# Attention over a user's history on Trainium2: fourteen weight columns on ScalarE, folds from chunk 2, a bank handed out later, the mask in three loads, and the last chunk's broadcasts in float32

## The chip, the cores and the metric

The kernel runs on all 8 cores of one Trainium2 chip, each with its own share of the batch and no traffic between them. The metric is the device time of the slowest core in microseconds (us). A core has a matrix engine (PE, TensorE), a vector engine (DVE), a scalar engine (ACT), a general engine (POOL, GpSimd) and SyncE (SP), which issues most of the transfers. Each runs its own program in order, and they wait for each other by semaphores.

## The reference, cut to what matters

```python
q = broadcast_to(query[:, None, :], keys.shape)              # 2048 x 200 x 128
att = concatenate([q, keys, q - keys, q * keys], axis=-1)    # 4*128
h1 = relu(einsum('bsk,kh->bsh', att, W1) + b1)               # 64
h2 = relu(einsum('bsh,hg->bsg', h1, W2) + b2)                # 64
scores = (einsum('bsg,go->bso', h2, W3) + b3)[..., 0]        # 2048 x 200
scores = where(mask == 0, -1e9, scores)
weights = softmax(scores, axis=-1)
output = einsum('bs,bsd->bd', weights, keys)                 # 2048 x 128
```

## The kernel before, in words

Each core has 256 batch rows, in 16 chunks of 16 rows. The keys of a chunk, 128 dimensions by 16 x 200 positions in float32, stand in one of seven places of `ring`, which SP loads in order; the first three chunks come in pieces.

Layer 1 is folded into one matmul per batch row: the part of W1 that works on the keys, on the difference and on the product is made into one 128x64 matrix per row, `we[:, r, :] = w4 * q[r] + w_key`, and the query's own part becomes the bias of the relu. DVE makes the matrices of rows 0 to 127: 16 rows singly (L625), then 14 blocks of 8 rows, each a product (L632) and a sum (L640). Both read tiles that stand in PSUM bank 3 (`w_key_ps`, `w4_ps`). POOL makes those of rows 128 to 255 column by column (L330), 64 columns in slices between its other work (`SLICES`).

PE goes through steps t. A step has layer 1 of 8 rows (L534, float32), in every second step layer 3 of a chunk (L573), and layer 2 of the step before (L546). ACT has the relus (L425, L435). Layer 3 of chunk n is in step 2n + 3 (`l3_step`).

The softmax of a chunk is: DVE copies the scores under the mask (L679) and takes the negated maximum (L683), ACT the exponential with its sum (L444), DVE the reciprocal (L686). So that the weighted sum over keys can run with 128 dimensions on the partitions, each row's 200 probabilities and its reciprocal are broadcast over partitions by PE (L590). As that is done in bf16, POOL first splits the float32 values into three bf16 parts that stand one below the other (`split_parts`, L340 to L351), and the selecting matrix `sel` adds the three up.

A unit is two rows; a chunk has eight units, broadcast in bursts of two, four bursts in two steps, `BURST`. A step has two places for a burst (`units_at(t, place)`). DVE multiplies each broadcast row with its keys and sums it (L699). Two kinds of unit are taken off it. Of a folded unit (`FOLDED`) ACT copies the broadcast out (L474), POOL multiplies and halves it twice (L369 to L381), and DVE sums a short rest (L707). Of a helped unit (`HELPED`) ACT copies the broadcast (L457), POOL multiplies (L360), and ACT sums each of the two rows (L465).

The four banks `ps_b0` to `ps_b3` are handed out in turn to scores and units (`bank_plan`), longest unused first; from step 33 on there are two more. Before it writes, PE waits until the former use is read (`free_bank`); the first use of bank 3 waits for all 14 blocks of weights. The order of DVE's work is written out: in every place first the softmax operations due, then the units' sums, then the rest of a fold, then the blocks of weights that `later` lists for it. The table `later` is read by place, which is 2t or 2t + 1.

The same order holds on ACT (L478 to L499): relus of layer 1, copies, exponential, relus of layer 2, then the helped units' copies and sums.

## Time and profile before

| | us |
|---|---|
| median of the runs shown (137.25 to 138.33) | 137.79 |
| the profiled execution | 138.18 |
| span of its slowest core (core 0) | 136.6 |
| shortest span of a core (core 4) | 132.7 |
| PE busy on core 0, of the span | 114.8 (84%) |
| DVE busy | 121.7 (89%) |
| ACT busy | 96.4 (71%) |
| POOL busy | 98.6 (72%) |

The chain that ended last gives PE 63% and DVE 22% of the span. Layer 1 (L534) has 29% of it, layer 2 (L546) 15% and the broadcasts (L590) 12%. The keys are 27 MB per core, and their transfers keep the DMA engines busy almost fully until about 50 us and end at about 99 us. PE is the busiest engine of the middle, DVE of the first 30 and of the last 20 us. PE's granted clock, by the page, is full but for a stretch around 32 us and the last 8 us.

### The profile page before, as it was taken

The page shows a single profiled execution, that of the slowest core. Times are in us where ns is not written, and L with a number is a line of the kernel's source. Part 1 is how long each engine was busy: PE and PEld are TensorE (multiplying, and loading weights), DVE is VectorE, ACT ScalarE, POOL GpSimd, SP SyncE. Part 2 cuts the span into 40 slices and gives each one's busy share as a digit, 9 for nine tenths or more (in the row PEclk, how much of TensorE's full clock was granted, in tenths as well). Part 3 has the DMA queues.
Part 4 walks back from the last instruction along what each step waited for, and adds up shares of the span by engine and source line. Part 5 has one row for each costly group of instructions (what it writes and reads, how often), then busy time and mean ns, then how long its engine had stood idle before and what let it go on. Part 6 is the DMA issues. An engine that isn't in the chain of part 4 may idle for free.

```text
span 136.6 us, 5639 instructions; the slowest of 8 cores (132.7 to 136.6 us)
## 1 busy us (share of the span) xinstructions
PE 114.8 (84%) x1547; PEld 65.2 (48%) x1547; DVE 121.7 (89%) x567; ACT 96.4 (71%) x256; POOL 98.6 (72%) x204
## 2 busy tenths in 40 slices
PE   4689586849999999999999999699999999875050
PEld 1144453425655555555556555455565656432010
DVE  1799999999779898989799999789998999999984
ACT  0246581936759595989898988698898989864282
POOL 7799998694958787618586868583868585878860
PEclk9999999996899999999999999999999999999655
DMA  3999999999999998949393959574900000000000
GB/s 76 190 287 317 306 360 355 343 321 341 241 150 348 389 356 278 345 152 348 140 363 123 377 165 367 161 326 124 368 18 7 0 5 5 5 0 0 2 5 22
DMA packets 3822, 27.62 MB, mean 202 GB/s; under 512 B 624, under 2 KB 880, under 8 KB 2080
## 3 DMA queue, kind: packets, MB, share of 16 engines
q1 hardware_dynamic: 3648, 27.22, 60.3%
q8 instruction: 14, 0.23, 0.8%
q14 instruction: 16, 0.13, 0.3%
q10 hardware_dynamic: 144, 0.04, 0.1%
HBM read 27.13 MB, written 0.13 MB: 199 GB/s over the span
## 4 chain that ended last, share of the span: by engine, by line
PE 63%; DVE 22%; issue 10%; DMA 2%; DVEq 1%
PE ps L534 29%; PE ps L546 15%; PE ps_b L590 12%; PE ps_b L573 7%; DVE junk L699 7%; DVE we L632 6%; DVE w_sb L661 3%; DMA par<-params 2%; DVE we L625 2%; DVE we L640 2%; DVE sc L679 1%; PE ps L590 0%; DVEq L698 0%; DVE ps_b L617 0%; DVE nmax L683 0%
## 5 line engine op out<-in xcount | busy, mean ns | idle before, releaser
L699 DVE SCALAR_TENSOR_TENSOR junk<-ring,ps_b 128x200 f32<-128x200 f32 x220 | 80.4, 423 | 3.0 <-PE ps_b L590 2.8
L534 PE MATMUL ps<-ring,we 128*64 128x200 f32 x512 | 54.0, 353 | 3.8 <-DMA ring<-keys 3.0
L425 ACT ACTIVATE h<-ps,bias 128x200 f32<-128x200 f32 x128 | 45.3, 430 | 7.6 <-PE ps L534 6.8
L534 PEld LDWEIGHTS ps<-ring,we 128*64 128x64 f32 x512 | 36.3, 142 | 17.1 <-issue 12.6
L435 ACT ACTIVATE h<-ps,par 128x400 f32<-128x400 f32 x64 | 34.6, 598 | 1.9 <-PE ps L546 1.8
L546 PE MATMUL ps<-h,par 64*64 64x400 f32 x256 | 31.9, 509 | 1.9 <-ACT h L435 1.8
L590 PE MATMUL ps_b<-parts,sel 64*64 64x201 bf16 x492 | 24.7, 263 | 8.1 <-DVE junk L699 4.3
L330 POOL TENSOR_SCALAR we<-par,w_key 128x128 f32<-128x128 f32 x64 | 29.6, 562 | 0.0
L590 PEld LDWEIGHTS ps_b<-parts,sel 64*64 64x64 bf16 x492 | 11.6, 107 | 31.8 <-issue 31.6
L340 POOL TENSOR_SCALAR high<-pr,par 128x201 bf16<-128x201 f32 x16 | 7.0, 437 | 18.1 <-DVE pr L686 18.1
L699 DVE DVE_READ_ACCUMULATOR junk<-ring,ps_b 128x1 f32 x220 | 18.2, 83 | 0.0
L444 ACT ACTIVATE pr<-sc,nmax 128x200 f32<-128x200 f32 x16 | 7.4, 463 | 14.6 <-DVE nmax L683 14.6
L573 PE MATMUL ps_b<-h,w_sb 128*32 128x200 f32 x240 | 13.3, 339 | 0.0
L546 PEld LDWEIGHTS ps<-h,par 64*64 64x64 f32 x256 | 10.0, 135 | 5.3 <-issue 4.9
L351 POOL TENSOR_TENSOR parts<-rest,middle 128x201 bf16<-128x201 f32 x16 | 9.1, 570 | 3.2 <-PE ps_b L590 2.1
L343 POOL TENSOR_TENSOR rest<-pr,high 128x201 f32<-128x201 f32 x16 | 9.1, 570 | 2.4
L369 POOL TENSOR_TENSOR fold_prod<-fold_prob,ring 128x400 f32<-128x400 f32 x10 | 9.6, 965 | 0.0
L632 DVE TENSOR_TENSOR we<-par,ps_b 128x512 f32<-128x512 f32 x14 | 9.4, 678 | 0.0
L640 DVE TENSOR_TENSOR we<-we,ps_b 128x512 f32<-128x512 f32 x14 | 9.4, 678 | 0.0
L345 POOL TENSOR_SCALAR middle<-rest,par 128x201 bf16<-128x201 f32 x16 | 7.0, 437 | 2.8 <-POOL rest L343 2.8
L573 PEld LDWEIGHTS ps_b<-h,w_sb 128*32 128x32 f32 x240 | 6.3, 109 | 5.5 <-issue 4.4
L679 DVE COPY_PREDICATED sc<-mask_sb,ps_b 128x200 f32<-128x200 int32 x15 | 5.7, 383 | 3.1 <-PE ps_b L573 2.6
(43 smaller groups left out, 78.3 us busy)
## 6 DMA issues: line engine op xcount, KB each, us to landing
ring<-keys SPq DMA_DIRECT2D x13, 1600.0 KB, 8.9
ring<-keys SPq DMA_DIRECT2D x4, 800.0 KB, 13.3
ring<-keys SPq DMA_DIRECT2D x4, 400.0 KB, 7.2
mask_sb<-mask SPq DMA_DIRECT2D x4, 121.9 KB
par<-params SPq DMA_DIRECT2D x1, 256.0 KB, 3.3
out<-out_t SPq DMA_DIRECT2D x2, 64.0 KB, 5.1
mask_sb<-mask SPq DMA_DIRECT2D x4, 28.1 KB
par<-params ACTq DMA_DIRECT2D x1, 37.0 KB, 3.4
```

The source lines that it names most:

```text
L330: ins = nc.gpsimd.tensor_scalar(we[:, WE_ROWS:, h], q_t[:, WE_ROWS:], w4[:, h:h + 1], w_key[:, h:h + 1], ALU.mult, ALU.add)
L343: nc.gpsimd.tensor_tensor(rest[:, :], pr[:, b, :], high[:, :], ALU.add).then_inc(split, 1)
L369: nc.gpsimd.tensor_tensor(fold_prod[:, :, :], fold_prob[:, x % 2, :, 0:S], keys_of_unit, ALU.mult).then_inc(fold_multiplied, 1)
L425: ins = nc.scalar.activation(h1[:, t % 2, j, u * S:(u + 1) * S], ps_1[k % 2][:, u * S:(u + 1) * S], ACT.Relu, bias=bias1[:, 2 * k + u:2 * ...
L435: nc.scalar.activation(h2[:, n % 2, t % 2, half, :], ps_2[half][:, 0:QT], ACT.Relu, bias=par[:, B2_AT:B2_AT + 1]).then_inc(relu2_done, 1)
L534: mm = pe.matmul(ps_1[k % 2][half * H:(half + 1) * H, u * S:(u + 1) * S], we[:, r, :], ring[:, n % RING, i * S:(i + 1) * S], start=True, s ...
L546: mm = pe.matmul(ps_2[half][j * H:(j + 1) * H, 0:QT], w2[half * H:(half + 1) * H, :], h1[half * H:(half + 1) * H, t % 2, j, :], start=True ...
L573: mm = pe.matmul(bank[32 * q:32 * (q + 1), 0:S], w3_sb[:, u, :], h2[:, n % 2, q // 2, q % 2, u * S:(u + 1) * S], start=u == 0, stop=u == 1)
L590: mm = pe.matmul(ps_b[BANK["unit", k][0]][half * H:(half + 1) * H, j * SC:(j + 1) * SC], sel[pair, q % 2, 2 * u + j, :], parts[pair, n % 2 ...
L632: nc.vector.tensor_tensor(we[:, r:r + WE_BLOCK, :], q_t[:, r:r + WE_BLOCK].unsqueeze(2).to_broadcast([P, WE_BLOCK, H]), w4_ps.unsqueeze(1) ...
L640: nc.vector.tensor_tensor(we[:, r:r + WE_BLOCK, :], we[:, r:r + WE_BLOCK, :], w_key_ps.unsqueeze(1).to_broadcast([P, WE_BLOCK, H]), ALU.ad ...
L699: nc.vector.scalar_tensor_tensor(out=junk[:, m % JUNK, :], in0=ring[:, n % RING, i * S:(i + 1) * S], scalar=bank[:, j * SC + S:(j + 1) * S ...
```

## The change

- The first work of ACT is now columns 50 to 57 of the weights for rows 128 to 255, and behind steps 0, 1 and 2 it makes two more each; POOL makes 50 columns, in slices that end at 32, 40, 47 and 50.
- Units 16 and 24 (the first of chunks 2 and 3) are folded too.
- Bank 3 is not handed out before step 6. DVE's blocks 9 to 13 stand one in each of the places 7 to 11.
- The mask is loaded in three parts (chunks 0 to 2, 3 to 7, 8 to 15), the first behind the fifth piece of keys, the others ahead of chunks 4 and 6.
- The last chunk is not split: PE broadcasts `pr` in float32 with `sel_last`, a float32 matrix that DVE clears at the start and ACT fills with four copies. Both it and the scale are negated, so the two signs cancel in the product.
- Units 124 and 126 join the helped ones.

```diff
-MASK_AFTER, MASK_FIRST = 5, 3
+MASK_AFTER = 4
+MASK_LOADS = [(0, 3), (3, 8), (8, 16)]
+MASK_AT = {1: 4, 2: 6}
...
-SLICES = (34, 42, 50, 57, 64)
+WE_BANK_FREE = 6
+POOL_H = 50
+ACT_H = {-1: (50, 58), 0: (58, 60), 1: (60, 62), 2: (62, 64)}
+SLICES = (32, 40, 47, 50)
...
-HELPED = [112, 114, 120, 122]
-FOLDED = [8 * n for n in range(4, 14)]
+HELPED = [112, 114, 120, 122, 124, 126]
+FOLDED = [8 * n for n in range(2, 14)]
...
-    plan, last = {}, {bank: None for bank in range(BANKS)}
+    plan, last = {}, {bank: None for bank in range(BANKS - 1)}
...
     for t in range(LAST_STEP):
+        if t == WE_BANK_FREE:
+            last = {BANKS - 1: None, **last}
         if t == NSTEP + 1:
...
             for n in range(PIECES[-1][0] + 1, NCH):
-                if n == RING - 1:
-                    load_mask(1, MASK_FIRST, NCH)
+                for part, at in MASK_AT.items():
+                    if n == at:
+                        load_mask(part)
...
                 if n == NCH - 1:
                     products(HELPED[0])
-                split_parts(n)
+                if n < NCH - 1:
+                    split_parts(n)
...
+            def columns(h0, h1):
+                for h in range(h0, h1):
+                    ins = nc.scalar.activation(we[:, WE_ROWS:, h], q_t[:, WE_ROWS:], ACT.Identity,
+                                               scale=w4[:, h:h + 1], bias=w_key[:, h:h + 1])
+                if h1 == H:
+                    ins.then_inc(act_slice, 1)
+
+            act.wait_ge(w1_ready, 2)
+            columns(*ACT_H[-1])
             act.wait_ge(params_loaded, 16)
+            act.wait_ge(sel_last_cleared, 1)
+            for q in range(QUADS):
+
+                rows = slice(32 * q, 32 * (q + 1))
+                nc.scalar.activation(sel_last[rows, q % 2, :, :],
+                                     par[rows, SEL_AT:SEL_AT + R4].unsqueeze(2).to_broadcast([32, R4, H]), ACT.Copy,
+                                     scale=par[rows, IS2_AT:IS2_AT + 1]).then_inc(sel_last_ready, 1)
...
                 for k in helped_at(t, 0):
                     help_sum(k)
+                if t in ACT_H:
+                    columns(*ACT_H[t])
...
-                    pe.wait_ge(parts_ready, UNITS[k][0] + 1)
+                    if UNITS[k][0] < NCH - 1:
+                        pe.wait_ge(parts_ready, UNITS[k][0] + 1)
+                    else:
+                        pe.wait_ge(sel_last_ready, QUADS)
+                        pe.wait_ge(rinv_ready, NCH)
                     free_bank("unit", k)
...
+                        chosen, source = (sel, parts) if n < NCH - 1 else (sel_last, pr)
                         for half in range(2):
                             mm = pe.matmul(ps_b[BANK["unit", k][0]][half * H:(half + 1) * H, j * SC:(j + 1) * SC],
-                                           sel[pair, q % 2, 2 * u + j, :], parts[pair, n % 2, :],
+                                           chosen[pair, q % 2, 2 * u + j, :], source[pair, n % 2, :],
                                            start=True, stop=True)
...
             nc.vector.memset(warm[:, :], 0.0).then_inc(warm_ready, 1)
+            nc.vector.memset(sel_last[:, :, :, :], 0.0).then_inc(sel_last_cleared, 1)
...
-            later = {6: [8], 7: [9, 10], 8: [11], 9: [12, 13]}
+            later = {6: [8], 7: [9], 8: [10], 9: [11], 10: [12], 11: [13]}
```

DVE's program around step 5, whose two places are 10 and 11. L632 and L640 are the product and the sum of a block of weights, L679, L683 and L686 the softmax of chunk 1, L699 the sums of units, two rows each. Before:

```order
L632 TENSOR_TENSOR we<-par,ps_b 128x512
L640 TENSOR_TENSOR we<-we,ps_b 128x512 x2
L679 COPY_PREDICATED sc<-mask_sb,ps_b 128x200
L699 SCALAR_TENSOR_TENSOR junk,out_t<-ring,ps_b 128x200 x2
L683 TENSOR_REDUCE nmax<-sc 128x1
L699 SCALAR_TENSOR_TENSOR junk,out_t<-ring,ps_b 128x200 x2
L686 RECIPROCAL pr<-rsum 128x1
L699 SCALAR_TENSOR_TENSOR junk,out_t<-ring,ps_b 128x200 x12
```

The same place of the changed kernel, where the lines are L671, L679 (now the sum of a block), L719, L723, L726 and L739:

```order
L679 TENSOR_TENSOR we<-we,ps_b 128x512
L719 COPY_PREDICATED sc<-mask_sb,ps_b 128x200
L739 SCALAR_TENSOR_TENSOR junk,out_t<-ring,ps_b 128x200 x2
L723 TENSOR_REDUCE nmax<-sc 128x1
L739 SCALAR_TENSOR_TENSOR junk,out_t<-ring,ps_b 128x200 x2
L671 TENSOR_TENSOR we<-par,ps_b 128x512
L679 TENSOR_TENSOR we<-we,ps_b 128x512
L726 RECIPROCAL pr<-rsum 128x1
L739 SCALAR_TENSOR_TENSOR junk,out_t<-ring,ps_b 128x200 x4
L679 TENSOR_TENSOR we<-we,ps_b 128x512
L739 SCALAR_TENSOR_TENSOR junk,out_t<-ring,ps_b 128x200 x8
```

Three block operations that stood ahead of the mask of chunk 1 now stand behind the sums of units 1 and 3, and the first use of bank 3 is unit 4, behind the last of them.

ACT's program at its end, from the copy of the second helped unit (114) on; L457 is the copy and L465 the sum of one row. Before:

```order
L457 COPY fold_prob<-ps_b 128x402
L465 ACTIVATE h,out_t<-h,fold_prob 128x200 x4
L457 COPY fold_prob<-ps_b 128x402 x2
L465 ACTIVATE h,out_t<-h,fold_prob 128x200 x4
L168 UNCONDITIONAL_BRANCH
```

And in the changed kernel, where these are L487 and L495:

```order
L487 COPY fold_prob<-ps_b 128x402
L495 ACTIVATE h,out_t<-h,fold_prob 128x200 x4
L487 COPY fold_prob<-ps_b 128x402 x2
L495 ACTIVATE h,out_t<-h,fold_prob 128x200 x2
L487 COPY fold_prob<-ps 128x402
L495 ACTIVATE h,out_t<-h,fold_prob 128x200 x2
L487 COPY fold_prob<-ps_b 128x402
L495 ACTIVATE h,out_t<-h,fold_prob 128x200 x4
L175 UNCONDITIONAL_BRANCH
```

Behind the sums of unit 120 there are now the copy of 124, the sums of 122, the copy of 126, and the sums of 124 and 126, in this order.

## Rows read from the trace of the kernel before

**Rows 1.** Spans of the cores and their mean granted clock

```profile
core 0: 136.6 us, clock 0.953
...
core 5: 136.0 us, clock 0.955
```

**Rows 2.** Timeline, core 0: start, length, engine, line, operation, count [idle before, releaser]

```profile
28.64 1.27 DVE L640 TENSOR_TENSOR we<-we,ps_b 128x512 f32<-128x512 f32 x2
...
30.07 0.37 PE L590 MATMUL ps_b<-parts,sel 64*64 64x201 bf16 x8 [1.81 <-DVE we L640]
...
31.48 2.74 PE L534 MATMUL ps<-ring,we 128*64 128x200 f32 x16
...
34.88 0.43 DVE L699 SCALAR_TENSOR_TENSOR junk<-ring,ps_b 128x200 f32<-128x200 f32 x1 [0.89 <-PE ps_b L590]
```

**Rows 3.** The chain that ended last, core 0: start, length, what

```profile
44.16 0.81 PE ps_b L573 x16
...
51.05 0.81 PE ps_b L573 x16
...
58.05 0.81 PE ps_b L573 x16
...
64.72 0.81 PE ps_b L573 x16
...
71.06 0.81 PE ps_b L573 x16
...
85.63 1.24 issue
```

**Rows 4.** Timeline, core 5, 26 to 37 us

```profile
26.26 2.55 PE L534 MATMUL ps<-ring,we 128*64 128x200 f32 x16
...
29.83 0.38 DVE L679 COPY_PREDICATED sc<-mask_sb,ps_b 128x200 f32<-128x200 int32 x1 [0.18 <-PE ps_b L573]
...
33.65 0.42 DVE L699 SCALAR_TENSOR_TENSOR junk<-ring,ps_b 128x200 f32<-128x200 f32 x1
...
36.09 0.42 DVE L699 SCALAR_TENSOR_TENSOR junk<-ring,ps_b 128x200 f32<-128x200 f32 x1
```

**Rows 5.** Timeline, core 5, around the mask of chunk 3

```profile
42.59 0.88 PE L573 MATMUL ps_b<-h,w_sb 128*32 128x200 f32 x16
...
44.01 0.38 DVE L679 COPY_PREDICATED sc<-mask_sb,ps_b 128x200 f32<-128x200 int32 x1 [0.63 <-DMA mask_sb<-mask]
...
50.62 0.89 PE L573 MATMUL ps_b<-h,w_sb 128*32 128x200 f32 x16
```

**Rows 6.** Timeline, core 0, the last 19 us

```profile
118.00 0.89 PE L546 MATMUL ps<-h,par 64*64 64x400 f32 x8
...
129.37 0.42 DVE L699 SCALAR_TENSOR_TENSOR junk<-ring,ps_b 128x200 f32<-128x200 f32 x1
...
129.59 0.82 PE L590 MATMUL ps_b<-parts,sel 64*64 64x201 bf16 x10 [3.29 <-DVE junk L699]
...
130.52 0.87 ACT L457 COPY fold_prob<-ps_b 128x402 f32<-128x402 f32 x2
...
131.20 2.16 POOL L360 TENSOR_TENSOR h<-fold_prob,ring 128x200 f32<-128x200 f32 x4 [1.23 <-ACT fold_prob L457]
...
132.96 0.46 ACT L465 ACTIVATE h<-h,fold_prob 128x200 f32<-128x200 f32 x1
...
134.19 0.42 DVE L699 SCALAR_TENSOR_TENSOR junk<-ring,ps_b 128x200 f32<-128x200 f32 x1
```

**Rows 7.** Timeline, core 0, the start

```profile
5.85 1.28 ACT L413 ACT_TABLE_LOAD   x1 [5.85 <-PE ps L508]
...
9.00 0.75 ACT L425 ACTIVATE h<-ps,bias 128x200 f32<-128x200 f32 x2 [1.49 <-PE ps L534]
...
12.22 4.21 DVE L661 COPY w_sb<-par 64x3 f32<-64x3 f32 x4
...
15.10 1.57 PE L534 MATMUL ps<-ring,we 128*64 128x200 f32 x16 [1.43 <-DMA ring<-keys]
```

More of the change, by code:

```diff
@@ L186, in build_program @@
         sel = sb("sel", [P, 2, R4, H], BF16)
+        sel_last = sb("sel_last", [P, 2, R4, H])
         neg = sb("neg", [P, 1])
@@ L219, in build_program @@
         params_loaded = sem("params_loaded")
-        mask_loaded = [sem("first_mask_loaded"), sem("rest_mask_loaded")]
+        mask_loaded = [sem(f"mask_loaded{part}") for part in range(len(MASK_LOADS))]
         first_keys = [sem(f"first_keys{i}") for i in range(len(PIECES))]
@@ L232, in build_program @@
         sel_ready = sem("sel_ready")
+        sel_last_cleared = sem("sel_last_cleared")
+        sel_last_ready = sem("sel_last_ready")
         neg_ready = sem("neg_ready")
@@ L237, in build_program @@
         we_slice = sem("we_slice")
+        act_slice = sem("act_slice")
         l1_done = sem("l1_done")
@@ L265, in _, with load_mask @@
         def _(sp):
-            def load_mask(part, n0, n1):
+            def load_mask(part):
+                n0, n1 = MASK_LOADS[part]
                 for q in range(QUADS):
@@ L276, in _ @@
                     sp.wait_ge(mask_cleared, 1)
-                    load_mask(0, 0, MASK_FIRST)
+                    load_mask(0)
             for n in range(PIECES[-1][0] + 1, NCH):
-                if n == RING - 1:
-                    load_mask(1, MASK_FIRST, NCH)
+                for part, at in MASK_AT.items():
+                    if n == at:
+                        load_mask(part)
                 if n >= RING:
@@ L331, in weights @@
                                                   ALU.mult, ALU.add)
-                if h1 == H:
+                if h1 == POOL_H:
                     ins.then_inc(we_slice, 1)
@@ L389, in _ @@
             for n in range(NCH):
-                upto = SLICES[n] if n < len(SLICES) else H
+                upto = SLICES[n] if n < len(SLICES) else POOL_H
                 if done < upto:
@@ L526, in layer1 @@
                     pe.wait_ge(we_slice, 1)
+                    pe.wait_ge(act_slice, 1)
                 if k >= 2:
@@ L676, in softmax @@
                     dve.wait_ge(filled, n + 1)
-                    if n in (0, MASK_FIRST):
-                        dve.wait_ge(mask_loaded[n > 0], 16 * QUADS)
+                    for part, (n0, _) in enumerate(MASK_LOADS):
+                        if n == n0:
+                            dve.wait_ge(mask_loaded[part], 16 * QUADS)
                     nc.vector.copy_predicated(sc[:, b, :], mask_sb[:, n, :],
```

## The prediction

> **What bounds the kernel now.** I began with the spans of the cores: they differ by 4 us, and the slowest, core 0 with 136.6 us and core 5 with 136.0 [rows 1], set the time. The sum is made against this profiled execution, 138.18 us: a span of 136.6 and 1.6 around it. The median of the runs shown is 137.79, 0.4 lower, and the forecast is moved onto it at the end.
>
> By the table of stages two engines, PE and VectorE (DVE), are nearly full between 28 and 60 us, so the chain and the timeline must say which holds the other. At 28 us it is DVE: its last two additions of weights end at 29.9, and PE's first broadcast has waited 1.81 us for them [rows 2]. The layer-1 group behind it then runs at half clock, 2.74 us, and DVE idles 0.89 us before unit 4 [rows 2]. From there on the chain shows layer 3 once per chunk. Its starts are 6.89, 7.00 and 6.67 us apart from 44.16 to 64.72, and then 6.34 [rows 3]. Nothing PE has to do changes in that stretch. What changes is that unit 32, in chunk 4, is the first whose rows DVE hands to ScalarE (ACT) and POOL. The surplus over 6.34 is DVE giving banks back late. At the end DVE sums rows almost without a gap until 134.6 [rows 6].
>
> **Folds from chunk 2.** Units 16 and 24 leave DVE: two row sums each of 0.35 us (eight of them start from 33.65 to 36.09 on core 5 [rows 4]), for one short reduction. That is some 0.5 us per chunk on an engine with well over 6 us of work in each. The three long periods would become what the first folded one and the next were, 6.67, 6.34 and 6.34: 0.22 + 0.66 + 0.33 = 1.2 us [rows 3]. ACT copies one more tile and POOL does one more fold in each of the two chunks; both carry that load without harm from 60 us on, and POOL has fewer columns of weights in front of it. Bounds: 0 (if other waits hold PE) and 1.4 (two times 0.70 taken away). I take -1.2.
>
> **Late bank, blocks 9 to 13 one per place.** Bank 3 holds the two weight tiles that the block operations read, so a broadcast into it waits for all 14 blocks. Before, unit 1 needed it; now unit 4 does. But three operations (the product of block 13, the additions of 12 and 13) now stand among the sums of units 0 to 3. DVE reaches the mask of chunk 1 three times 0.60 us earlier, at 28.1, and there it must wait for the scores, which on core 0 end at 28.25 (30.07 less 1.81 [rows 2]). Then come the mask with its gap (0.4), unit 0 (0.7), the maximum (0.3), unit 1 (0.7), two operations (1.2), the reciprocal (0.2), units 2 and 3 (1.4) and the last addition (0.7): 28.3 + 5.6 = 33.9. PE, which would be through with its layer 1 at 31.3, waits there for 2.6 us: the stall has moved and not gone. Unit 4's first sum comes at about 34.4 against 34.88 [rows 2]. Core 0 gains 0.5.
>
> Core 5 is the other case. Its layer 1 of this step was itself at half clock (2.55 us at 26.26), its scores are ready only at 29.8, and blocks filled the time: the mask stood at 29.83 behind only 0.18 us of idling [rows 4]. Now DVE has nothing to do there for 2 us, and the three operations come on top: 29.8 + 5.6 = 35.4 for the last addition, unit 4 at 35.85 against 33.65 [rows 4]. That is +2.2 us. Bounds for the edit: -0.9 (the whole idling of core 0 gone) and +2.2, and +1.2 more if the 2.6 us of idling put the next layer 1 at half clock as on core 0 (2.74 against 1.57 [rows 2, 7]). I take -0.5 on core 0 and +2.2 on core 5.
>
> **Mask in three loads.** On core 5 the mask of chunk 3 waited 0.63 us for its load, and the layer-3 period around it is 8.03 us against 6.89 on core 0 [rows 3, 5]. The part for chunks 3 to 7 now goes ahead of chunk 4's keys, so this goes: 0 on core 0, -1.1 on core 5. It costs four more issues on SP and puts one piece of chunk 1's keys behind the first mask, which may bring layer 1 of step 3 up to 1 us later; DVE's blocks, which bound PE until 29.9, cover that.
>
> **ScalarE's columns and sel_last.** ACT waited 5.85 us and then loaded its table in 1.28 [rows 7]. Were the load to start as late as now, 8 columns at 0.37 (two relus of 200 elements take 0.75 [rows 7]), four copies of 32x256 at 0.43 (two of 128x402 took 0.87 [rows 6]) and the bias at 0.4 would put the first relu at 12.2 instead of 9.00 [rows 7]. It will be less, as the columns wait for w_key alone and not for PE. Two more columns behind each of three steps add 0.7 each. The cover is PE's wait for keys until 15.10, 1.43 us long [rows 7], and behind it the blocks on DVE. I take 0; without the cover it would be up to 3.2. The second memset on DVE lies in its wait for the parameters.
>
> The four small copies of W3 take DVE 4.21 us in the middle of POOL's columns [rows 7]. The Trainium skill ("SBUF — State Buffer", Who interferes with whom) says that such a copy on VectorE and a GpSimd operation exclude each other, each for one whole instruction. By that, an estimate from this page and the columns' pace, the copies would cost about half of what the trace has, and moving columns off POOL could give the rest back. POOL's first run is only two columns shorter and still covers the copies, so I put down no gain by either.
>
> **Last chunk in float32, six helped units.** The split on POOL goes, and PE's 3.29 us without work ahead of chunk 15 [rows 6] with most of it. In float32 a burst of two units has the columns and passes of a layer-2 group, 0.89 us [rows 6]; at half clock, by 2.74 / 1.57, 1.55 us. Now the order. Burst 3 (units 124, 125) needs the bank of unit 119, whose sums DVE ends at 129.8 as before [rows 6]; it ends at 130.75 to 131.45. DVE then has only four units left in this chunk and ends at 132.6 to 133.3, against 134.6 [rows 6]. But ACT has four units instead of two, in program order: copy 124, sums of 122, copy 126, sums of 124, sums of 126. With 0.43 to 0.45 for a copy and 0.5 for a sum with its accumulator (0.46 without [rows 6]) that is 0.45 + 1.0 + 0.45 + 1.0 + 1.0 = 3.9 behind burst 3: 134.65 to 135.4. POOL's products, 0.54 each (four in 2.16 [rows 6]), run ahead of it. So the helper chain takes DVE's place as what ends last: 0 to +0.8. I take +0.5, nearer to half clock, since PE idles between the bursts as it does now.
>
> **Sum.** Core 0: -1.2 - 0.5 + 0 + 0.5 = -1.2, a span of 135.4. Core 5: -1.2 + 2.2 - 1.1 + 0.5 = +0.4, a span of 136.4. The slowest core decides, and which core is late with chunk 1's scores depends on where its clock falls; I take 135.9, the middle, plus 1.6 and minus 0.4: 137.1 us.
>
> **Rivals.** First, it ends slower than before: the moved wait at bank 3. What decides is the start of chunk 1's mask, later than 29 us on the slowest core, and then layer 1 of step 7 at half clock. That is 136.4 + 1.2 = 137.6, or 138.8 us on the median's scale, and up to 140.6 where in addition the folds bring nothing and a longer stretch of half clock costs 0.6. For it: core 5's rows. Against: it needs two falls of the clock.
>
> Second, clearly faster: PE keeps full clock where the wait was (-0.9), the folds give 1.4, PE's stall of 1.24 us at 85.6 on core 0 [rows 3], which has no releaser in the profile, doesn't come back, and the helper chain costs nothing: 136.6 - 3.5 = 133.1, so 134.3 us. For it: the stall is no part of the kernel's own order. Against: all of it must fall together on the slowest of eight cores.
>
> Third, the folds bring nothing, because DVE leaves chunks 0 and 1 as late as before and PE stays tied to it: 137.1 + 1.2 = 138.3.
>
> **How the numbers follow.** The forecast (136.1 to 138.1) has 0.48. The first rival has 0.20, of which 0.05 lie beyond +2% (140.5). The second has 0.20, of which 0.12 lie under -2% (135.0), and the third 0.12. 2% is about what a measurement of this kernel can tell from no change. So faster 0.12, same 0.83, slower 0.05. The range reaches to 135.0, where the second rival becomes a clear gain, and to 139.5, inside the first rival's tail, and leaves out less than 0.2.
>
> **What would show it.** In the changed profile: layer-3 starts 6.3 to 6.7 us apart from the third to the sixth (folds); PE's first broadcast right behind layer 3 of chunk 1, and then a wait of 2 to 3 us for the last addition of weights ahead of unit 4 (late bank); no wait for a mask; and at the end a chain through ACT's sums and not DVE's. I am wrong if DVE still ends last, if PE's wait ahead of unit 4 is under 1 us, or if the early ACT work shows up as a wait of PE behind 15 us.

## The result and the profile after

The changed kernel takes 142.91 us (median of 11 runs) against 138.25 for the kernel before on the same chip: the ratio is 1.0345, with an interval of 1.0311 to 1.0379. It is slower by 3.5%, outside the range of the prediction (135.0 to 139.5), which expected next to no change. Some executions of every kernel fall into a slower state of the chip, and ratios, intervals and means below leave them out, while the times are medians of all executions. The profiled execution has these spans (the view of the cores):

```profile
core 0: 136.7 us, clock 0.959
...
core 5: 141.9 us, clock 0.941
```

Core 0 stands, in this execution, where it stood in [rows 1]; all other cores are 2 to 8 us later. The slowest core alone is a poor guide here, so I use a second measure throughout: the mean over the eight cores, either of their spans or of the start of one chunk's layer 3. Layer 3 of a chunk starts on average at

| | chunk 0 | 1 | 2 | 3 | 6 | 15 | span |
|---|---|---|---|---|---|---|---|
| before | 18.79 | 26.91 | 35.90 | 42.74 | 63.33 | 120.41 | 134.55 |
| after | 21.07 | 27.29 | 38.13 | 46.24 | 65.69 | 123.75 | 138.72 |

So 2.3 us are lost at the start, all but 0.4 of it is back at chunk 1, 1.9 are lost on the way to chunk 2, another 1.3 to chunk 3, 1.1 come back by chunk 6 (the folds), and about 1 goes on the way to chunk 15 and 0.8 behind it.

**The start.** The timeline of the kernel after, core 5 (start, length, engine, line, operation; in brackets the idle time and who ended it):

```profile
5.68 3.31 ACT L427 ACTIVATE we<-par,w_key 128x128 f32<-128x128 f32 x8
8.79 2.06 ACT L439 ACTIVATE sel_last<-par 32x256 f32<-32x256 f32 x4
...
11.39 1.38 ACT L455 ACTIVATE h<-ps,bias 128x200 f32<-128x200 f32 x4
...
12.28 2.76 PE L567 MATMUL ps<-ring,we 128*64 128x200 f32 x16 [3.05 <-ACT h L455]
...
20.75 0.88 PE L606 MATMUL ps_b<-h,w_sb 128*32 128x200 f32 x16
...
21.90 0.39 DVE L719 COPY_PREDICATED sc<-mask_sb,ps_b 128x200 f32<-128x200 int32 x1 [2.57 <-PE ps_b L606]
```

ACT's first relu stands at 11.39 where [rows 7] had 9.00. TensorE (PE) waits 3.05 us for it, not for keys, and the next layer 1 runs at half clock, 2.76 us where the same sixteen matmuls take 1.57 at full clock. VectorE (DVE), which [rows 2] showed as the engine that PE waits for, now runs out of blocks that may stand ahead of the first mask, and idles 2.57 us.

**The late bank.** The same core behind layer 3 of chunk 1:

```profile
27.65 0.37 PE L628 MATMUL ps_b<-parts,sel 64*64 64x201 bf16 x8
...
33.55 0.37 PE L628 MATMUL ps_b<-parts,sel 64*64 64x201 bf16 x8 [2.29 <-DVE we L679]
...
34.09 0.43 DVE L739 SCALAR_TENSOR_TENSOR junk<-ring,ps_b 128x200 f32<-128x200 f32 x1 [0.90 <-PE ps_b L628]
```

The wait of 1.81 us ahead of unit 0 [rows 2], which six cores had, has become 2.3 us (2.5 on one core) ahead of unit 4, on all eight. Behind it, layer 1 of step 7 ran wholly or in part at half clock on six of them (1.94 to 2.71 us instead of 1.57); the table of stages of the kernel after, core 2 (stretch, its length, busy times with counts, granted clock, DMA share, GB/s), shows it:

```profile
32.00:34.00 2.00, 0.47 (x6) 0.10 (x2) 2.00 (x11) 1.36 (x5) 1.02 (x3) 1.00 0.97 358
34.00:36.00 2.00, 1.24 (x20) 0.95 (x22) 1.10 (x6) 0.00 (x0) 1.85 (x5) 0.90 1.05 368
36.00:38.00 2.00, 2.00 (x19) 1.14 (x13) 1.86 (x13) 1.12 (x2) 2.00 (x5) 0.50 1.06 198
```

PE is busy 0.47 of the 2 us that hold the wait, and the granted clock then falls to 0.50, the 1.2 GHz level.

**A stop that was hardly there before.** Step 8 has its layer 1 in two halves. Core 5 again:

```profile
38.56 0.90 PE L567 MATMUL ps<-ring,we 128*64 128x200 f32 x8
42.66 1.09 PE L567 MATMUL ps<-ring,we 128*64 128x200 f32 x8 [3.20 <-issue]
...
44.41 0.43 DVE L739 SCALAR_TENSOR_TENSOR junk<-ring,ps_b 128x200 f32<-128x200 f32 x1 [2.98 <-PE ps_b L628]
```

Between the halves PE stands still for 3.20 us, and nothing in the records releases it ("issue"); DVE then starves for 2.98 us. Seven cores have the stop, of 0.74 to 3.20 us and 11.7 us in sum; the kernel before had 0.58 us at this place on two cores. (On cores 0 and 6 the records name a relu of ACT as the releaser, but the relus that PE needs here, those of step 7, had ended before the stop began, on core 0 at 37.55 for a stop from 39.48.)

**Folds, mask, end.** The chain of core 0, whose rows of before are [rows 3]:

```profile
45.41 0.81 PE ps_b L606 x16
51.81 0.81 PE ps_b L606 x16
58.33 0.81 PE ps_b L606 x16
64.68 0.81 PE ps_b L606 x16
```

The periods are 6.40, 6.52 and 6.35 us, where [rows 3] had 6.89, 7.00 and 6.67. No mask waits for its load: that of chunk 3 on core 5, [rows 5], now waits for its scores:

```profile
48.87 0.38 DVE L719 COPY_PREDICATED sc<-mask_sb,ps_b 128x200 f32<-128x200 int32 x1 [1.31 <-PE ps_b L606]
```

From the last layer 3 to the end of the span it takes 14.94 to 15.03 us on every core, against 14.08 to 14.20 before. What ends last on core 5:

```profile
137.02 0.42 DVE L739 SCALAR_TENSOR_TENSOR junk<-ring,ps_b 128x200 f32<-128x200 f32 x1
...
136.08 0.50 ACT L487 COPY fold_prob<-ps 128x402 f32<-128x402 f32 x1
...
138.88 0.46 ACT L495 ACTIVATE h<-h,fold_prob 128x200 f32<-128x200 f32 x1
...
139.38 0.46 ACT L495 ACTIVATE h<-h,fold_prob 128x200 f32<-128x200 f32 x1
```

DVE's last sum, which closed [rows 6], is over at 137.4; ACT's sums of the helped units go on until 139.84.

### The profile page after: what moved, and what is told of

The parts are those of the page before. It is cut to its first block, busy times and chain, and to the rows that moved or that the text cites. A ratio compares the mean times of both kernels' runs of the same rounds, so it can differ in the third digit from the quotient of the medians.

```text
span 141.9 us, 5746 instructions; the slowest of 8 cores (136.7 to 141.9 us)
## 1 busy us (share of the span) xinstructions
PE 117.2 (83%) x1579; PEld 67.1 (47%) x1579; DVE 117.4 (83%) x554; ACT 107.3 (76%) x286; POOL 96.8 (68%) x198
## 4 chain that ended last, share of the span: by engine, by line
PE 58%; DVE 14%; issue 13%; ACT 9%; DMA 2%; DVEq 1%; POOL 1%; ACTq 0%; POOLq 0%
PE ps L567 27%; PE ps L579 13%; DVE junk L739 11%; PE ps_b L628 9%; PE ps_b L606 7%; ACT we L427 2%; DMA par<-params 2%; ACT h L455 1%; DVE sc L719 1%; ACT sel_last L439 1%; PE ps L628 1%; ACT h L495 1%; DVE nmax L723 1%; ACT h L465 1%; ACT L427 1%
## 5 line engine op out<-in xcount | busy, mean ns | idle before, releaser
L739 DVE SCALAR_TENSOR_TENSOR junk<-ring,ps_b 128x200 f32<-128x200 f32 x214 | 78.3, 424 | 6.5 <-PE ps_b L628 6.4
L567 PE MATMUL ps<-ring,we 128*64 128x200 f32 x512 | 53.2, 350 | 8.6 <-ACT h L455 3.4
L465 ACT ACTIVATE h<-ps,par 128x400 f32<-128x400 f32 x64 | 34.6, 598 | 6.0 <-PE ps L579 6.0
L579 PE MATMUL ps<-h,par 64*64 64x400 f32 x256 | 31.4, 534 | 0.2
L628 PE MATMUL ps_b<-parts,sel 64*64 64x201 bf16 x468 | 23.2, 263 | 6.1 <-DVE we L679 2.3
L628 PEld LDWEIGHTS ps_b<-parts,sel 64*64 64x64 bf16 x468 | 10.7, 108 | 30.8 <-issue 30.5
L343 POOL TENSOR_SCALAR we<-par,w_key 128x128 f32<-128x128 f32 x50 | 23.1, 561 | 0.0
L739 DVE DVE_READ_ACCUMULATOR junk<-ring,ps_b 128x1 f32 x214 | 17.8, 83 | 0.0
L719 DVE COPY_PREDICATED sc<-mask_sb,ps_b 128x200 f32<-128x200 int32 x15 | 5.8, 384 | 7.2 <-PE ps_b L606 6.0
L382 POOL TENSOR_TENSOR fold_prod<-fold_prob,ring 128x400 f32<-128x400 f32 x12 | 11.6, 966 | 0.0
L579 PEld LDWEIGHTS ps<-h,par 64*64 64x64 f32 x256 | 9.5, 140 | 2.5 <-issue 2.4
L356 POOL TENSOR_TENSOR rest<-pr,high 128x201 f32<-128x201 f32 x15 | 8.5, 570 | 2.2
L679 DVE TENSOR_TENSOR we<-we,ps_b 128x512 f32<-128x512 f32 x14 | 9.5, 681 | 0.0
L671 DVE TENSOR_TENSOR we<-par,ps_b 128x512 f32<-128x512 f32 x14 | 9.4, 680 | 0.0
L504 ACT COPY fold_prob<-ps_b 128x402 f32<-128x402 f32 x12 | 5.9, 495 | 3.8 <-PE ps_b L628 3.8
## 6 DMA issues: line engine op xcount, KB each, us to landing
ring<-keys SPq DMA_DIRECT2D x4, 800.0 KB, 12.2
```

The source lines that it names most:

```text
L343: ins = nc.gpsimd.tensor_scalar(we[:, WE_ROWS:, h], q_t[:, WE_ROWS:], w4[:, h:h + 1], w_key[:, h:h + 1], ALU.mult, ALU.add)
L382: nc.gpsimd.tensor_tensor(fold_prod[:, :, :], fold_prob[:, x % 2, :, 0:S], keys_of_unit, ALU.mult).then_inc(fold_multiplied, 1)
L465: nc.scalar.activation(h2[:, n % 2, t % 2, half, :], ps_2[half][:, 0:QT], ACT.Relu, bias=par[:, B2_AT:B2_AT + 1]).then_inc(relu2_done, 1)
L567: mm = pe.matmul(ps_1[k % 2][half * H:(half + 1) * H, u * S:(u + 1) * S], we[:, r, :], ring[:, n % RING, i * S:(i + 1) * S], start=True, s ...
L579: mm = pe.matmul(ps_2[half][j * H:(j + 1) * H, 0:QT], w2[half * H:(half + 1) * H, :], h1[half * H:(half + 1) * H, t % 2, j, :], start=True ...
L628: mm = pe.matmul(ps_b[BANK["unit", k][0]][half * H:(half + 1) * H, j * SC:(j + 1) * SC], chosen[pair, q % 2, 2 * u + j, :], source[pair, n ...
```

## The experiments

Each run stands against the kernel before, measured beside it on the same chip; its core spans average 134.5 to 134.7 us each time. "Mean" is the mean of the core spans over the executions compared, 138.9 for the kernel after. Stops, waits and starts of chunks are read from the one profiled execution of each kernel.

### One part undone

**The late bank**: four banks from the start, blocks in their old places.

```diff
-    plan, last = {}, {bank: None for bank in range(BANKS - 1)}
+    plan, last = {}, {bank: None for bank in range(BANKS)}
-        if t == WE_BANK_FREE:
-            last = {BANKS - 1: None, **last}
-            later = {6: [8], 7: [9], 8: [10], 9: [11], 10: [12], 11: [13]}
+            later = {6: [8], 7: [9, 10], 8: [11], 9: [12, 13]}
```

> The changed kernel with bank 3 handed out from the start and blocks 9 to 13 in places 7 to 9, as before. Theory A (the moved wait is a loss or nothing): the wait of 2.3 us ahead of unit 4 goes and one of 1 to 2 us ahead of unit 0 comes back, layer 3 of chunk 2 within 0.5 us of the changed kernel's 36.6 on core 0, ratio 1.03 to 1.04. Theory B (the 2.3 us of idling make PE's clock fall in step 7 and shift its arrival in step 8): 1 to 2 us come back, ratio 1.02 to 1.027.

139.38 us, ratio 1.0081 (1.0044 to 1.0119), mean 135.8. The wait of 1.81 us ahead of unit 0 is back on every core, layer 1 behind it is at half clock on four cores (2.3 to 2.9 us) instead of six, and the stop in step 8 is left on one core (0.85 us). The late bank costs 3.1 us of the mean inside the new kernel.

**The new end**: the last chunk split into bfloat16 parts, no `sel_last`, units 124 and 126 not helped.

```diff
-HELPED = [112, 114, 120, 122, 124, 126]
+HELPED = [112, 114, 120, 122]
-                if n < NCH - 1:
-                    split_parts(n)
+                split_parts(n)
```

> The changed kernel with the last chunk split on POOL and broadcast in bf16, no sel_last at all, and four helped units; the columns on ACT, the folds, the late bank and the mask loads stay. Theory A (the helper chain costs 0 to 0.8 us at the end and sel_last's 2.1 us on ACT cost the start as much as the columns do): from layer 3 of chunk 15 to the end 14.1 us instead of 15.0, the first relu near 9.4 instead of 11.4, together 1.5 to 3 us less, ratio 1.013 to 1.024. Theory B (the new tail is a gain and sel_last is covered): it gets slower, ratio 1.035 to 1.045.

138.63 us, ratio 1.0008 (0.9962 to 1.0055), mean 134.2. The end is 14.1 us again, but that is 0.9 of a gain of 4.7, more than the 1.5 to 3 us of theory A: with `sel_last` gone, layer 3 of chunk 0 starts at 19.3 on average instead of 21.1, and the stop in step 8 is on three cores only (1.28 to 1.83 us). The gains of these two runs, 3.1 and 4.7, add up to far more than the 4.3 that were lost, so the parts don't simply add.

**ScalarE's columns** back on GpSimd (`POOL_H = 64`, the old slices).

> The changed kernel with all 64 weight columns back on POOL (slices as before) and none on ACT; sel_last is still filled by ACT. Theory A (ACT's early work: ten columns and sel_last push the relus of steps 0 to 2 back, and everything behind them): the first relu comes near 9.9 us instead of 11.4, layer 3 of chunk 0 near 19.5 instead of 20.8, and 1.5 to 2.5 us come back, ratio to before 1.015 to 1.025. Theory B (PE's stall in step 8 and the wait ahead of unit 4 cost the time): chunk 0 comes earlier, but layer 3 of chunk 3 does not move by more than 0.5 us and the ratio stays at 1.03 or above.

141.48 us (139.52 to 143.03, without an interval), mean 136.2 over two executions and 136.8 over all five. The first relu is at 8.0 to 9.0 us, layer 3 of chunk 0 starts at 19.0 again, and only two cores stop in step 8 (1.01 and 2.38 us), yet another wait appears. PE on core 4 of this kernel:

```profile
60.14 0.37 PE L622 MATMUL ps_b<-parts,sel 64*64 64x201 bf16 x8 [1.30 <-POOL parts L363]
```

GpSimd (POOL), with all 64 columns and two more folds, brings the parts of chunk 6 late; that period is 7.2 to 7.9 us on the eight cores.

**The mask's loads** as before.

```diff
-MASK_LOADS = [(0, 3), (3, 8), (8, 16)]
-MASK_AT = {1: 4, 2: 6}
+MASK_LOADS = [(0, 3), (3, 16)]
+MASK_AT = {1: 6}
```

> The changed kernel with the mask loaded as before: chunks 0 to 2 behind the sixth piece of keys, chunks 3 to 15 ahead of chunk 6. Theory A (the order of transfers decides when PE's stall without a releaser in step 8 ends, since its instructions come by transfers too): the stall of 0.7 to 3.2 us in step 8 is gone or under 0.6 on most cores, and 1 to 3 us come back, ratio 1.01 to 1.027. Theory B (the stall comes wherever PE arrives early at that place of its program): it stays, and the old mask wait of about 1 us is added, ratio 1.035 to 1.045.

144.03 us, ratio 1.038 (1.0297 to 1.0464), mean 138.5: neither a gain nor a loss that the scatter would let one see. The stop in step 8 came on four cores only, but up to 5.67 us long (core 2 of this kernel):

```profile
45.53 1.60 PE L567 MATMUL ps<-ring,we 128*64 128x200 f32 x8 [5.67 <-issue]
```

### One part alone, and pairs

**The kernel before with the late bank alone.**

> The kernel before with one part of the change alone: the fourth bank joins in step 6 and blocks 9 to 13 of the weights stand one per place. Theory 1 (the late bank is a loss by itself): the wait of TensorE ahead of unit 4 is about 2.3 us, it puts TensorE's step 8 where its first layer stops with no releaser shown (1 us and more on at least three cores), and the time is 140.5 to 142. Theory 2 (the bank hurts only with the late start of the new kernel): the wait moves, nothing stops in step 8, and the time is 138 to 139. Theory 3, the prediction's step: core 0 gains 0.5, core 5 loses about 2.

139.67 us, ratio 1.017 (1.008 to 1.026), mean 135.5, from two executions only (135.6 over all five): 0.8 more than before. The wait ahead of unit 4 is 2.5 us on most cores, and no core stops in step 8. Theory 1 is wrong on the stop, and theory 2 on the time: the bank is a loss by itself, but of 0.8 in the mean and not 3.1.

**The kernel before with the folds alone.**

```diff
-FOLDED = [8 * n for n in range(4, 14)]
+FOLDED = [8 * n for n in range(2, 14)]
```

> The kernel before with one part of the change alone: GpSimd folds from chunk 2 on. Theory 1 (the prediction's step): periods of layer 3 of 6.3 to 6.4 us in chunks 4 and 5 instead of 6.9 to 7.0, and the time is 137.1, 1.2 us below that of before. Theory 2 (GpSimd, which has all 64 columns here, comes late with its parts at chunk 6, as it did in the new kernel without ScalarE's columns): one period of 7 us or more at chunk 6, and the time is 137.8 to 138.6.

137.93 us, ratio 1.0007 (0.9978 to 1.0035). The period into chunk 5 falls from 7.0 to 6.5 us on nearly all cores, and the one into chunk 6 takes it back: 7.1 to 7.7 us on seven cores, where it was 6.3 to 6.7. The timeline of this kernel, core 3:

```profile
52.96 3.30 POOL L330 TENSOR_SCALAR we<-par,w_key 128x128 f32<-128x128 f32 x7
...
58.11 0.57 POOL L351 TENSOR_TENSOR parts<-rest,middle 128x201 bf16<-128x201 f32 x1 [0.21 <-POOL middle L345]
...
59.30 0.37 PE L590 MATMUL ps_b<-parts,sel 64*64 64x201 bf16 x8 [1.31 <-POOL parts L351]
```

Seven columns, 3.30 us, stand ahead of POOL's split of chunk 5, behind a fold that was not there before. On three cores the mask of chunk 3 also waited for its load, 1.89 to 2.52 us, as these kept the old loads.

**The copies into `sel_last` moved** from ACT's start to steps 16 to 19, one each.

> The new kernel with ScalarE's four copies into sel_last moved from the start into steps 16 to 19, one each; the rest stays. Theory 1 (what the start lost by ScalarE's work is lost for good): layer 3 of chunk 0 starts about 1.1 us earlier than in the new kernel (19.6 instead of 20.7), and the time is 141.8; the end from the last layer 3 stays at 15.0 us. Theory 2 (the stop in step 8 takes back what the start gives, since it ends at a time that does not move with TensorE): the stop is longer by as much, and the time is 142.5 to 143.3.

140.46 us, ratio 1.0162 (1.0102 to 1.0223), mean 136.4. Chunk 0's layer 3 is at 19.0 and step 8 stops on one core only. This is 2.4 us of time, more than the 1.1 that theory 1 allowed, and theory 2 had the stop grow: it does not take the gain back, it goes too. The copies cost something in their new place: chunk 8 comes 7.27 us behind chunk 7, which takes 6.34 in the kernel before and 6.70 in the kernel after.

**Both undone**: the old bank and late copies.

> The new kernel with the four banks from the start and the old places of the blocks, and with the copies into sel_last in steps 16 to 19: no late bank and nothing of sel_last at the start, while the last chunk keeps its float32 broadcasts and six helped units. Theory 1: 139.4 of the run with the old bank less the start's 1.1 gives 138.3, and the end from the last layer 3 stays at 15.0 us. Theory 2 (as between the new kernel and the run with late copies, 2.4): 137.0, which would make the new end worth nothing.

138.98 us, ratio 1.0061 (1.0024 to 1.0099), mean 135.5, and the end takes 14.7 to 15.1 us. Four kernels now make a square (mean of core spans, us):

| | copies at the start | copies in steps 16 to 19 |
|---|---|---|
| late bank | 138.9 | 136.4 |
| old bank | 135.8 | 135.5 |

Alone, the early copies cost 0.3 and the late bank 0.9 (0.8 in the kernel before). Together they cost 3.4: 2.2 us, give or take 0.6 by the scatter of the executions, exist only where both are. In the profiled executions 0.9 of it is there at chunk 3, behind the stop in step 8, and 0.9 more comes between chunks 3 and 6, where the kernel with neither loses 0.7 us per core to later stops of the same kind and the other three at most 0.1.

**What the stop is.** First, eight tiny matmuls more, behind the warming ones:

```diff
+            for _ in range(8):
+                pe.matmul(ps_b[0][:, 0:8], warm[:, 0:P], warm[:, 0:8], start=True, stop=True)
```

> The new kernel with eight tiny matmuls (8 columns each, into a bank that nobody reads before it is written again) put into TensorE's program behind the warming ones, where TensorE waits for its first data anyway. Every later instruction stands 16 places further on in TensorE's program. Theory 1 (the stop with no releaser in step 8 is TensorE waiting for the next piece of its program): it leaves the place between the two halves of step 8's first layer and shows up to eight matmuls earlier, on the same number of cores. Theory 2 (the stop belongs to what the kernel does there, a buffer or a semaphore that the records don't show): it stays between the two halves, with 0.7 to 3.2 us on six cores. The time says nothing here: 141 to 144.

The timeline of this kernel, core 0:

```profile
38.60 0.34 PE L630 MATMUL ps_b<-parts,sel 64*64 64x201 bf16 x8
42.64 2.36 PE L569 MATMUL ps<-ring,we 128*64 128x200 f32 x16 [3.69 <-issue]
```

143.40 us in one execution. All sixteen matmuls of layer 1 now follow the stop: it has moved eight matmuls earlier, on all six cores that show one (0.95 to 3.69 us). It belongs to a place in PE's program, not to what the kernel does there, as theory 1 has it. The view of the DMA queues of the kernel after (packets, MB, share of 16 engines) has two queues that carry programs:

```profile
q8 instruction: 14, 0.23, 0.6%
q14 instruction: 16, 0.13, 0.3%
```

The packets of q8, 16 KB each, have times of their own. The same view of core 5, for nothing but the stretch from 39.5 to 39.6 us:

```profile
q8 instruction: 1, 0.02, 92.9%
```

The share is of 16 engines for 0.1 us, so this packet alone took 1.49 us: from 39.56 to 41.05, inside the stop. On the eight cores of the kernel after:

| core | packet of q8 | the stop ends | behind the packet |
|---|---|---|---|
| 0 | 39.05 to 40.25 | 41.86 | 1.61 |
| 1 | 36.06 to 36.96 | no stop | |
| 2 | 41.35 to 42.44 | 43.85 | 1.41 |
| 3 | 39.43 to 40.65 | 42.12 | 1.47 |
| 4 | 38.92 to 40.26 | 41.77 | 1.51 |
| 5 | 39.56 to 41.05 | 42.66 | 1.61 |
| 6 | 40.34 to 41.52 | 43.03 | 1.52 |
| 7 | 40.41 to 41.46 | 43.16 | 1.69 |

The stop ends 1.4 to 1.7 us behind the packet on every core that has one, and on the one without a stop the packet started at least 2.9 us earlier. The rule holds beyond this place: in the profiled executions of all kernels here, each stop of PE of 0.45 us or more without a releaser ends 1.2 to 2.0 us behind a packet of q8. So PE waits there for the next piece of its program. With late bank and late start together that piece is late: the same packet starts at 33.3 to 36.2 us in the kernel before, at 35.2 to 36.7 with the old bank, and with late copies at 32.2 to 34.0, but for core 2, at 38.1, the one core that stops.

Second, the kernel after with fewer transfers at that time: chunk 6's keys wait for the end of step 8's layer 1.

```diff
+                if n == 6:
+                    sp.wait_ge(l1_done, 18)
```

> The new kernel; SyncE holds the transfer of chunk 6's keys back until layer 1 of step 8 is done (it is needed only in step 12), so that the DMA engines have little to do from about 36 us to the end of step 8's layer 1. Theory 1 (TensorE stops in step 8 because its own instructions are fetched through the DMA engines that the keys keep full): the stop of 0.7 to 3.2 us on six cores becomes shorter than 0.6 us, and the time is 140 to 141.5. Theory 2 (the stop belongs to the place in the program and not to the load on the DMA engines): it stays on five or six cores and the time is 142.5 to 143.5.

144.91 us, ratio 1.0507: slower than the kernel after. The stop in step 8 was left on three cores with 0.74, 1.01 and 2.11 us, 3.9 in sum instead of 11.7. But the 2.11 us came on a core whose transfers moved 19 GB/s from 40 to 44 us, against 382 to 410 on the cores of the kernel after: its packet had started at 39.58. Other stops without a releaser came where the delayed keys rushed in. The timeline of this kernel, core 4:

```profile
51.73 0.28 PE L630 MATMUL ps_b<-parts,sel 64*64 64x201 bf16 x3 [1.85 <-issue]
```

Every core has one or more between 51 and 69 us, of up to 1.85 us, where the kernels before and after have none. That stops are longer where transfers are dense fits this, but one execution each doesn't show it. The forecast time of 140 to 141.5 was wrong, since the load was moved and not removed.

### The end, and what can be kept

Four kernels with the old bank differ in the broadcasts of the last chunk and in the count of helped units. Without the change to the end:

> The new kernel with two parts undone: all four banks from the start with the old places of the weights' blocks, and the last chunk in bfloat16 with four helped units and without sel_last. What is left of the change: ScalarE's 14 columns, the folds from chunk 2 and the mask in three loads. Theory 1 (losses add): 138.6 of the run without the new tail and 139.4 of the run without the late bank, each against 142.9, give 142.9 - 4.3 - 3.5 = 135.1. Theory 2 (both removed the same stop in step 8): only the start's 1.1 and the end's 0.9 come off 139.4, which gives 137.4, about 1 below before, which is the folds' share.

137.19 us, ratio 0.994 (0.9906 to 0.9975), mean 133.4. This has the columns, the folds and the mask's loads alone, and it beats the kernel before. Theory 2 was close (137.4 us): undoing the bank and undoing the end had each removed the same joint loss, so their gains don't add.

With float32 broadcasts, late copies and four helped units:

> As the run before it in this list, but with four helped units (112, 114, 120, 122), so that VectorE sums the rows of units 124 and 126 itself; the broadcasts of the last chunk stay float32. Theory 1 (the end loses by the chain through ScalarE and GpSimd of the fifth and sixth helped units): the end from the last layer 3 is 14.1 us as before, time 137.4. Theory 2 (it loses by the float32 broadcasts, which hold TensorE longer): the end is 15.0 us or more, time 138.3 or above.

138.05 us, ratio 0.9965 (0.9923 to 1.0008), mean 134.2. Now with the split and six helped units:

> The new kernel with the old bank, and with the last chunk split into bfloat16 parts as before, without sel_last, but with the six helped units. Theory 1 (six helped units lengthen the end's chain): the end from the last layer 3 is 14.6 us or more and the time 137.7 to 138.2, against 137.19 with four. Theory 2 (they relieve VectorE, which sums last before): the end is 13.6 us and the time 136.7.

139.64 us, ratio 1.0105 (1.0071 to 1.0139), mean 136.0. From the last layer 3 to the end of the span:

| | four helped | six helped |
|---|---|---|
| bfloat16, split on GpSimd | 14.1 | 16.3 to 16.5 |
| float32 | 13.5 to 14.1 | 14.7 to 15.1 |

Two more helped units lengthen the end by 1.2 us on average with float32 and by 2.2 with the split; the float32 broadcasts shorten it, by 0 to 0.6 with four and by 1.4 with six. Over the whole kernel that gain is used up with four (mean 134.2 against 133.4), as the copies into `sel_last` in steps 16 to 19 make chunk 8 come 0.9 us later. The last rows with float32 and four helped, core 5:

```profile
130.45 0.08 DVE L740 DVE_READ_ACCUMULATOR junk<-ring,ps_b 128x1 f32 x1
...
128.74 0.19 ACT L486 ACTIVATION_READ_ACCUMULATOR h<-h,fold_prob 128x1 f32 x1
```

DVE's last sum ends at 130.5, 1.6 us behind ACT's. With six it is the other way round, by 2.4 us (139.84 against 137.4).

**The mask's loads by themselves**: the kernel with the old end and bank, and the old loads.

> The kernel that kept only ScalarE's columns, the folds from chunk 2 and the mask in three loads, with the mask in its two old loads. Theory 1 (the prediction's step: the third load of the mask is worth nothing on a core that was not held up and 1.1 us on one that was): 137.2 to 137.8 against 137.19, and one or two cores wait for the mask ahead of chunk 3. Theory 2 (as in the new kernel, where the old loads cost 1.1): 138.3, with a longer stop of TensorE in step 8.

138.46 us, ratio 1.0034 (0.9995 to 1.0073), mean 134.7 against 133.4. The third load is worth 1.3 us here. Without it the masks of chunk 3 waited for their load on five cores, 0.46 to 1.28 us, and PE behind them on two (0.79 and 0.58 us), and four cores stopped in step 8 for up to 1.4 us. That profiled execution was the fastest of its kernel, so where the whole 1.3 us go is not shown; and in the kernel after the old loads cost nothing in the mean (138.5 against 138.9).

**A candidate**: the old bank, columns, folds and three loads; float32 with four helped units; GpSimd clears `sel_last` at chunk 8 and writes a quarter of it behind its folds in each of the next four chunks.

```diff
+                if n == 8:
+                    nc.gpsimd.memset(sel_last[:, :, :, :], 0.0).then_inc(sel_last_cleared, 1)
+                if 9 <= n < 9 + QUADS:
+                    nc.gpsimd.tensor_scalar(sel_last[rows, q % 2, :, :], ...).then_inc(sel_last_ready, 1)
```

> A candidate: all banks from the start, the old places of the blocks, ScalarE's 14 columns, folds from chunk 2, mask in three loads, float32 broadcasts of the last chunk with four helped units, and sel_last written by GpSimd behind its folds of chunks 8 to 11 (cleared at chunk 8). Theory 1 (the end of 13.5 to 14.1 us of the run with four helped units, without what the copies cost ScalarE at the start or in steps 16 to 19): 136.5 to 136.9. Theory 2 (the end gains nothing beyond 14.1 us): 137.2. Theory 3 (GpSimd's work delays the folds or the parts): above 137.5, with periods over 6.5 us at chunks 9 to 12.

136.92 us, ratio 0.9898 (0.9845 to 0.995), mean 133.5. It is 1.0% faster than the kernel before. Its mean equals that of the kernel without the new end, so the float32 broadcasts are not shown to bring anything more.

## Why the prediction was wrong

**Folds, -1.2: right in the periods, and right only with the columns.** Alone they are worth nothing, because the fold puts POOL behind by chunk 6. The prediction did say that POOL "has fewer columns of weights in front of it", but costed the columns at nothing and gave the folds the whole gain. Columns, folds and the mask's loads together are -1.2 in the mean.

**Mask, 0 on core 0 and -1.1 on core 5:** the mean over cores is -1.3 with the old bank, more than either end led one to expect, and nothing in the kernel after. The -1.1 was also read from a period with something else in it. PE of core 5 in the kernel before, in the middle of the 8.03 us:

```profile
47.76 0.28 PE L590 MATMUL ps_b<-parts,sel 64*64 64x201 bf16 x3 [0.96 <-issue]
```

A packet of q8 had ended at 46.34, 1.42 us ahead of it. So 0.96 us of that period are a wait for the program, and not for the mask.

**Late bank, -0.5 and +2.2:** the mechanism was right. PE's first broadcast stands behind layer 3 of chunk 1, the wait is 2.3 us for 2.6 forecast, and by itself the edit costs 0.8, between the two cases. What missed was its consequence: undone in the kernel after, it gives 3.1 us back. The first rival called half clock in step 7 something that "needs two falls of the clock"; it was there on six of eight cores. With the old bank four cores had it.

**ScalarE's columns and `sel_last`, taken as 0: this is the step that failed.** With the late bank in place, the four copies at the start cost 2.5 us of the mean (138.9 against 136.4) and not 0. The first relu came at 11.39 to 12.18 (at most 12.2 was forecast), so the delay was sized rightly. The cover was real only in part: of 2.3 us at chunk 0 there are 0.4 left at chunk 1, and the copies cost 0.3 in the mean with the old bank. But "DVE's blocks until 29.9" were costed as if DVE kept working through them, while 2.57 us of it went into idling ahead of the first mask. The prediction's own sign of being wrong, a wait of PE behind 15 us for ACT, came (0.39 us at 19.04 on core 5), small; the large one came ahead of it, at 12.28. Moving columns off POOL did not shorten the four W3 copies either: they take either 1.6 to 1.8 or 3.4 to 4.2 us, in the kernel after, in that with all 64 columns on POOL, and in the kernel before alike, so the caution in the prediction about the Trainium skill's rule ("SBUF — State Buffer", Who interferes with whom) stands, and no run here ties the longer time to the columns.

**The term that was missing:** 2.2 us that exist only with late bank and late start together. The sum added the two as if each were covered by itself. In the kernel after the next piece of PE's program arrives late in the middle of step 8. All such stops of 0.3 us and more, added up over the profiled execution, take 2.1 us per core there, 0.7 with late copies, 0.9 with the old bank and 1.1 with both undone, which makes 1.6 of the 2.2. The prediction had such stops only as a gain that might come (1.24 us at 85.6 [rows 3]); that a change of timing could lengthen another was no rival of it.

**The end, +0.5:** it was +0.9, and the chain is the one forecast. From the copy of unit 124 on, ACT's work took 136.08 to 139.84, 3.8 us for a forecast of 3.9. What the sum lacked is the comparison that the last table makes: the float32 part shortens the end, and the two more helped units lengthen it by 1.2 to 2.2.

The steps from before (134.6 in the mean) to after (138.9), by the kernels run: columns, folds and mask -1.2; float32 with copies in steps 16 to 19 +0.8; two more helped units +1.3; copies moved to the start +0.3; late bank +0.9 by itself, and +2.2 by meeting the late start.

Still open: why the packet with the program's next piece starts some 4 to 6 us later, on seven cores, when bank and start are both late, and how much the other transfers have to do with it. Open too are 0.6 of the 2.2 us, and a period of 6.70 instead of 6.34 us at chunk 8 in the kernels with the copies at the start.

## What to carry to other kernels

A wait covers added work only as long as the engine behind it has something else to do: follow the cover one engine further, here to DVE idling ahead of its first mask. Two delays that each cost little are to be run together and apart, for their sum was 1.2 us and their joint cost 3.4. When an engine stands still and nothing releases it, look for the packets that carry its program. When an idle engine is given the work of another's tail, cut it so that both end at once, and look at which now ends last.

## What the hardware showed that was not expected

TensorE stops for 0.5 to 5.7 us at fixed places in its program, with no releaser, and goes on 1.2 to 2.0 us behind a 16 KB packet of the queue q8; sixteen more instructions ahead of it moved such a stop by exactly eight matmuls. The kernel before has such stops as well (0.58 us in step 8, and 0.96 us at 47.8 and 1.51 us at 86 on core 5). An ACT write of one column of weights (128x128) took 0.41 us in a row of eight, or 0.50 in pairs between other work, and one of 32x256 took 0.51 us, both above what was taken from rows of other shapes (0.37 and 0.43).
